# Turning the first normalized tiles in 32x32 blocks on VectorE in place of TensorE

**Profiler page.** One profiled execution on the slowest core, in us unless ns is written; L12 is line 12 of the kernel. 1 busy time (PEld: TensorE's weight loads), 2 busy tenths in 40 slices (PEclk: granted clock), 3 DMA queues, 4 the chain that ended last, 5 costly groups with the idle time before them and its releaser, 6 DMA issues.

```text
span 187.0 us, 3490 instructions
## 1 busy us (share of the span) xinstructions
PE 181.5 (97%) x1346; PEld 171.1 (92%) x1346; DVE 141.4 (76%) x278; ACT 114.0 (61%) x224; POOL 32.8 (18%) x36
## 2 busy tenths in 40 slices
PE   7799999999999999999999999999999999999994
PEld 7699998999999898989988999888998999999993
DVE  0479765969698555983981996999884995898994
ACT  4096649967472895672387378999796633622220
POOL 3344050140611200000002000201130200020571
DMA  5986869737200000000000000000000001101106
GB/s 186 342 307 230 307 225 390 257 123 245 96 0 4 0 0 0 4 0 0 0 4 0 0 0 4 4 0 0 4 0 0 4 0 56 56 4 51 61 5 224
DMA packets 5200, 14.91 MB, mean 80 GB/s; under 512 B 704, under 2 KB 960, under 8 KB 5184
## 3 DMA queue, kind: packets, MB, share of 16 engines
q1 hardware_dynamic: 5184, 14.69, 22.1%
HBM read 12.59 MB, written 2.10 MB: 79 GB/s over the span
## 4 chain that ended last, share of the span: by engine, by line
PE 81%; DMA 6%; DVE 5%; ACT 2%; POOL 1%; SPq 1%; issue 1%
PE ps L290 18%; PE ps L291 18%; PE ps L292 18%; PE ps L348 7%; PE ps L433 4%; PE ps L429 4%; PE ps L431 4%; DMA x_ring<-lead 4%; PE ps L455 4%; DMA x_ring<-x 2%; DVE xlo_ring L1055 2%; PE ps L494 2%; POOL r L966 1%; SPq L250 1%; PE ps L405 1%; ACT xhi_ring L659 1%
## 5 line engine op out<-in xcount | busy, mean ns | idle before, releaser
L659 ACT ACTIVATE xhi_ring<-x_ring 128x512 fp32r<-128x512 f32 (+1 forms) x36 | 27.2, 770 | 6.0 <-DMA x_ring<-lead 3.6
L290 PE MATMUL ps<-wtok_hi,xhi_ring 128*128 128x256 f32 x96 | 26.9, 281 | 0.0
L292 PE MATMUL ps<-wtok_lo,xhi_ring 128*128 128x256 f32 x96 | 26.7, 278 | 0.0
L291 PE MATMUL ps<-wtok_hi,xlo_ring 128*128 128x256 f32 x96 | 26.7, 278 | 0.0
L659 ACT ACTIVATE xn_hi<-ps 128x512 fp32r<-128x512 f32 x24 | 13.1, 594 | 11.7 <-PE ps L348 11.7
L796 ACT ACTIVATE x_ring<-ps,vecs 128x512 f32<-128x512 f32 x16 | 11.0, 685 | 14.2 <-PE ps L292 14.0
L290 PEld LDWEIGHTS ps<-wtok_hi,xhi_ring 128*128 128x128 f32 x96 | 18.0, 188 | 0.0
L292 PEld LDWEIGHTS ps<-wtok_lo,xhi_ring 128*128 128x128 f32 x96 | 18.0, 188 | 0.0
L291 PEld LDWEIGHTS ps<-wtok_hi,xlo_ring 128*128 128x128 f32 x96 | 18.0, 188 | 0.0
L290 PE MATMUL ps<-c_hi,xhi_ring 128*128 128x256 f32 x64 | 18.0, 281 | 0.0
L291 PE MATMUL ps<-c_hi,xlo_ring 128*128 128x256 f32 x64 | 17.8, 278 | 0.0
(11 more groups left out here) (144 smaller groups left out, 543.9 us busy)
## 6 DMA issues: line engine op xcount, KB each, us to landing
x_ring<-x SPq DMA_DIRECT2D x12, 512.0 KB, 4.2
out<-h SPq DMA_DIRECT2D x7, 256.0 KB, 2.0
x_ring<-lead SPq DMA_DIRECT2D x3, 512.0 KB, 7.5
wtok<-conv_w SPq DMA_DIRECT2D x2, 512.0 KB, 4.4
wtok<-qkv_w SPq DMA_DIRECT2D x1, 768.0 KB, 5.4
x_ring<-lead SPq DMA_DIRECT2D x2, 256.0 KB, 4.5
k<-lead SPq DMA_DIRECT2D x1, 512.0 KB, 5.4
x_ring<-chan SPq DMA_DIRECT2D x1, 512.0 KB, 3.7
```

Of the source, the lines that this page charges most:

```text
L290: nc.tensor.matmul(bank_ap, w_hi, m_hi_, start=first, stop=False)
L291: nc.tensor.matmul(bank_ap, w_lo, m_hi_, start=False, stop=False)
L292: return nc.tensor.matmul(bank_ap, w_hi, m_lo_, start=False, stop=last)
L659: nc.scalar.activation(dst, src, ACT.Copy).then_inc(done, 1)
```

**Timings so far.**

| | before |
|---|---|
| time, median of 3 runs (lowest to highest) | 188.77 us (188.66 to 188.99) |
| the profiled execution's own time | 188.69 us |
| its span | 187.0 us |
| TensorE busy (products) | 181.5 us, 97% |
| VectorE busy | 141.4 us, 76% |
| ScalarE busy | 114.0 us, 61% |
| GpSimd busy | 32.8 us, 18% |
| granted TensorE clock | 1.00 of full speed in every stretch looked at |

**Task.**

```python
def _L0_tok_ref(x, weight, weighted_sum):
    return jnp.einsum('bhid,oi,od->bho', x, weighted_sum, weight)

def _L0_attn_ref(x, ...):
    xn = _rmsnorm(x, scale1)
    qkv = jnp.einsum('bnc,fc->bnf', xn, qkv_w)
    ...
    q, k = (phi(q), phi(k))          # phi = exp(-0.5 t^2)
    kv = jnp.einsum('bhnd,bhne->bhde', k, v)
    z = 1.0 / (jnp.einsum('bhnd,bhd->bhn', q, k.sum(2)) + 1e-06)
    out = jnp.einsum('bhnd,bhde,bhn->bhne', q, kv, z)
    ...
    return x + gamma * mlp

h = _L0_tok_ref(x, L0_tok_weight, L0_tok_weighted_sum)
h = h + _L0_attn_ref(_layernorm(h, axis=-1), ...)
h = h + _L0_ffn_ref(_layernorm(h, axis=-1), L0_ffn_w_freq_real, L0_ffn_w_freq_imag, L0_ffn_bias)
```

**Patch.** The turns of `xn` leave TensorE. VectorE now turns each batch in 16 transposes: each reads 32 partitions (tokens) of all four tiles and both channel halves and writes 32x32 blocks into 32 other partitions of `xn_turned`, which lies in a part of `u` that is not yet used. The split into `xn_hi` and `xn_lo` reads this tile in place of a bank of PSUM, and goes by channel half in place of pair of tiles. Its place in the order of ScalarE and VectorE moves back within the batch; that of batch 3 goes into the first attention batch.

```diff
+QUAD = 32
+QUADS = P // QUAD
+XT_BLOCKS = QUADS * QUADS
...
+        xn_turned = u[:, B - 2, :, :].rearrange("p t n -> p (t n)").rearrange("p (c t n) -> p c t n", c=CH, t=TT)
...
-            def xt(b):
-                for p in range(PAIRS):
-                    pe.wait_ge(xn_ready, TT * b + PAIR * (p + 1))
-                    if b >= 1:
-                        pe.wait_ge(xnlo_ready, PAIRS * (b - 1) + p + 1)
-                    if b == B - 1 and p == 0:
-                        pe.wait_ge(m_raw, 1)
-                    turn(XT_BANKS[p], xn, p).then_inc(xt_done, 1)
...
                 tok_mix(b, 2)
-                xt(b - 1)
                 tok_mix(b, 3)
             dft_m()
             for j in range(TT):
                 qkv(0, j)
-            xt(B - 1)
             qkv(0, 4)
...
                     if b >= 1:
-                        act.wait_ge(xt_done, PAIRS * (b - 1) + t // PAIR + 1)
+                        act.wait_ge(blocks_ready, XT_BLOCKS * b)
...
             def xn_split(b):
-                for p in range(PAIRS):
-                    act.wait_ge(xt_done, PAIRS * b + p + 1)
-                    copy(xn_hi[:, b, :, pair_cols(p)], turned(XT_BANKS[p]), xnhi_ready)
+                act.wait_ge(blocks_ready, XT_BLOCKS * (b + 1))
+                for c in range(CH):
+                    copy(xn_hi[:, b, c, :], xn_turned[:, c].rearrange("p t n -> p (t n)"), xnhi_ready)
...
-                if b >= 1:
-                    xn_split(b - 1)
                 h_out(b)
...
                 if b + 2 < B:
                     x_split(b + 2, 1)
+                if 1 <= b < B - 1:
+                    xn_split(b - 1)
...
-            xn_split(3)
+            xn_split(2)
...
                 g_split(b - 1)
+                if b == 1:
+                    xn_split(3)
...
+            def turn_blocks(b):
+
+                dve.wait_ge(xn_ready, TT * (b + 1))
+                if b >= 1:
+                    dve.wait_ge(xnlo_ready, CH * b)
+                for a in range(QUADS):
+                    tokens = slice(a * QUAD, (a + 1) * QUAD)
+                    for j in range(QUADS):
+                        rows = slice(j * QUAD, (j + 1) * QUAD)
+                        nc.vector.transpose(
+                            xn_turned[rows, :, :, tokens],
+                            xn[tokens, :, :].rearrange("p t (c n) -> p c t n", c=CH)[:, :, :, rows]
+                        ).then_inc(blocks_ready, 1)
...
                     x_lo_split(b + 1, 2)
                 if b >= 1:
-                    xn_lo_split(b - 1)
+                    turn_blocks(b - 1)
                 stats1(b)
...
                     uv_center(1)
+                if 1 <= b < B - 1:
+                    xn_lo_split(b - 1)
             proj_scale()
             c2_scale()
             m_join()
-            xn_lo_split(3)
+            xn_lo_split(2)
             m_lo_split()
+            turn_blocks(3)
             layernorm1(0)
...
                 g_lo_split(b - 1)
+                if b == 1:
+                    xn_lo_split(3)
                 layernorm1(b)
```

More of the change, by code:

```diff
@@ L58 @@
 TOK_BANKS = (None, (6, 7), (0, 1), (2, 3))
-XT_BANKS = (4, 5)
 DFT_U_BANK, DFT_V_BANK, DFT_M_BANK = 6, 7, 4
@@ L215, in build @@
                              "m_raw", "m_ready", "mhi_ready", "mlo_ready"))
-        bn1_ready, mv1_ready, st1_ready, r1_ready, nm1_ready, xn_ready, xt_done, xnhi_ready, xnlo_ready = (
-            sem(n) for n in ("bn1_ready", "mv1_ready", "st1_ready", "r1_ready", "nm1_ready", "xn_ready", "xt_done",
-                             "xnhi_ready", "xnlo_ready"))
+        bn1_ready, mv1_ready, st1_ready, r1_ready, nm1_ready, xn_ready, blocks_ready, xnhi_ready, xnlo_ready = (
+            sem(n) for n in ("bn1_ready", "mv1_ready", "st1_ready", "r1_ready", "nm1_ready", "xn_ready",
+                             "blocks_ready", "xnhi_ready", "xnlo_ready"))
         qkv_done, ksq_ready, qsq_ready, k_ready, q_ready, v_ready = (
@@ L399, in dft_m @@
                 pe.wait_ge(uv_ready, 2 * 2)
-                pe.wait_ge(xnlo_ready, PAIRS * (B - 2) + 1)
                 for m in range(CH):
@@ L413, in qkv @@
                 if j == 0:
-                    pe.wait_ge(xnlo_ready, PAIRS * (b + 1))
+                    pe.wait_ge(xnlo_ready, CH * (b + 1))
                 if n == 0:
@@ L481, in q_turn @@
                 if b == 0:
-                    pe.wait_ge(xnlo_ready, PAIRS * B)
+                    pe.wait_ge(m_raw, 1)
                 else:
@@ L1116, in xn_lo_split @@
             def xn_lo_split(b):
[L1117 to L1121, removed]
+                for c in range(CH):
+                    dve.wait_ge(xnhi_ready, CH * b + c + 1)
+                    nc.vector.tensor_tensor(xn_lo[:, b, c, :], xn_turned[:, c].rearrange("p t n -> p (t n)"),
+                                            xn_hi[:, b, c, :].bitcast(F32), ALU.subtract).then_inc(xnlo_ready, 1)
+            def turn_blocks(b):
[10 more added lines that the diff above has]
+                        ).then_inc(blocks_ready, 1)
             def layernorm1(b):
```

**Effect.** New time over old: 1.1511, so slower.

The changed kernel takes 217.32 us (median of 4 runs, 217.01 to 218.04) against 188.88 us for the kernel before on the same chip: a ratio of 1.1511, 95% interval 1.1479 to 1.1543. Its profiled execution took 217.33 us, with a span of 215.6 us against 187.0 us, so 28.6 us are to be found in the trace.

What follows compares the result with a forecast made beforehand. TensorE was taken as never short of work, but held up by VectorE's transposes ahead of kv_mask of batch 0: 21 to 26 us less 1 to 4 us of slack, 17 to 25, likeliest 19 us, so 208 us, range 200 to 219.

Steps and rivals of the forecast that it cites:

- The main cause: 64 transposes added on VectorE ahead of kv_mask of batch 0, which TensorE's next turn waits for: 21 to 26 us.
- The price of a transpose: On VectorE, 0.33 to 0.40 us each, estimated from four moment instructions of as many elements taking 1.40 us.
- The clock: No term in the forecast; behind kv_mask of batch 0 it said only that TensorE is the limit again, nothing won back.
- The slack: VectorE's idle time ahead of kv_mask of batch 0, 2.11, 1.14 and 0.65 us: 1 to 4 us of it used.
- The waits: On TensorE: token mix about 1 us (batch 2), 5 us (batch 3), DFT product about 4 us, rest in first attention batch.
- TensorE's gain: 32 turns and one 0.33 us wait removed from TensorE, at most 3.6 us, which vanish in its waits.
- The opposite outcome: Transposes over 32 partitions cost about 0.1 us, fit in VectorE's free time, only 3.6 us count: 185.3 us; faster 3%.

**Why the prediction held, and which steps missed.**

The prediction was 208 us, with a range of 200 to 219 us; 217.32 us was measured. The direction and the place were right, the size was 9 us short, and the range held it near its upper end. By its own terms the sum ended at 25 us, 213.8 us in all: the time fell inside the range by the margin above them, which no term stands for. That is luck as far as the size goes.

**The main cause was named rightly.** The step: the added transposes stand on VectorE ahead of the masking of the first attention batch (`kv_mask` of batch 0), and TensorE waits behind it. `kv_mask` moved from 73.50 to 100.29 us, 26.8 of the span's 28.6 us. Adding the 64 transposes to the kernel before, with all of TensorE's turns kept, gave 218.77 us; keeping everything else of the change but turning each batch by 4 wide transposes (1.34 us a batch for 7.44 us, without moving blocks between groups of partitions) gave 190.27 us.

**The price of a transpose was mis-sized.** The step: 0.33 to 0.40 us each, from moment instructions of the same number of elements, 21 to 26 us in all. Measured: 0.465 us, 29.8 us in all. Moment instructions overlap each other (0.41 us each, 0.33 us from start to start), and so did transposes over 128 partitions (0.40 us each, 0.335 us from start to start). The change's transposes write to another group of 32 partitions each time, and each began only 0.03 us behind the end of the one before. With the same number of transposes over 32 partitions, each writing to the partitions that it read, a batch took 5.76 us, 0.36 us each, which is inside the forecast price, and the kernel 210.21 us. This is the larger of the two terms that missed.

**The clock was left out.** The step: TensorE is the limit again behind `kv_mask`, and nothing is won back. Nothing was, but a further 2.3 us were lost: TensorE had waited 6.2 us, its granted clock fell to 0.50 just ahead of its first turn behind `kv_mask`, and 2.50 us of work took 4.82 us. With 20 unused products in that wait the clock stayed at 1.00 and the kernel took 214.8 us. The clock was also lower in earlier stretches (0.60 from 62 to 70 us, 0.79 from 78 to 85 us, 0.72 from 85 to 92 us). In these stretches VectorE's timeline shows no wait for TensorE, and TensorE's 6.2 us wait for VectorE came behind them, so the lower clock there did not reach the end.

**The slack was right, at the low end of its bounds.** The step: 1 to 4 us of VectorE's idle time ahead of `kv_mask` used up, since ScalarE slips too. Measured: 1.1 us; VectorE's waits for ScalarE's high parts of `xn` and `m` were 1.87 and 1.18 us, where they had been 2.11 and 1.14 us, the 0.65 us wait ahead of `kv_mask` is gone, and so is one of 0.48 us that the forecast didn't list. What the sum left out on the same side: one of the four batches' subtractions, 1.2 us, moved behind `kv_mask`. It made the stretch shorter, and hid a little of the miss in the price.

**The waits came where they were forecast, with sizes off by up to 2 us.** The step: token mix waits about 1 us in batch 2 and 5 us in batch 3, the DFT product 4 us, the rest in the first attention batch. Measured: 2.8 and 5.4 us (8.2 us in two waits), 2.2 us, and 6.4 + 6.2 us. How they split does not matter much, as the sum is set by VectorE: with the transposes moved behind the moments the waits for x splits shrank from 8.2 to 2.4 us, those of the DFT product (2.2 to 6.0 us) and for `kv_mask` (6.2 to 7.8 us) grew, and the kernel still took 210.93 us.

**TensorE's gain did vanish.** The step: the turns' 3.6 us are lost in the waits. The kernel that kept all the turns and only added the transposes took 218.77 us against 217.32 us, with intervals of the ratios that overlap, and its `kv_mask` came 0.9 us later because all four batches' subtractions still stood ahead of it.

The opposite outcome, 185.3 us (188.77 us less 3.6 us is 185.2), needed transposes of about 0.1 us because they cover only 32 partitions. They cost more than the wide ones, not less: 0.465 us against 0.335 us.

**What to carry to other kernels.**

Moving work from a full engine to one that is 76% busy on average says nothing until the next instruction that the full engine waits for is found: here all four batches of transposes stood ahead of one such instruction, with little over 1 us of usable slack for 30 us of work. Price a transpose by its elements per partition and by whether it overlaps its neighbour: over 32 partitions it cost no less here than over 128 (0.33 us in place, 0.465 us with a new output group each time, 0.335 us over 128). Where the order is free, try to keep input and output in one group of 32 partitions from one instruction to the next; a full turn can't, as each of its 16 blocks pairs another input group with another output group. When a change opens waits on TensorE of several us, look for a lower granted clock behind them, and count it only where the work behind the wait is what ends last.

**What the runs showed of the hardware that was not expected.**

- A VectorE transpose of 256 fp32 elements per partition starts every 0.335 us over 128 partitions, and every 0.465 us over 32 when the group of output partitions changes each time. Over 32 partitions in place a batch of 16 averages 0.36 us. So a new output group at every instruction, in place of one at every fourth, cost about 1.7 us a batch (7.44 against 5.76 us), and the use of 16 instructions in place of 4 the larger part of the rest (16 times 0.33 us against 1.34 us).
- TensorE stood idle from 94.6 to 100.83 us. Its granted clock was 1.00 from 98 to 99 us, 0.58 from 99 to 100 us, 0.50 from 100 to 106 us and 1.00 from 106 to 107 us: the first 5 us of work behind the wait ran at the lower level.
- A plain fp32 product of 128x128 counts as two records and took 0.22 us (42 in the 9.37 us from 96.20 to 105.57 us), while a turn of the same size takes 0.10 us (four in 0.41 us): fillers have to be sized from a row of their own kind.
